# Attention scores of two heads in float32r parts on two row tiles, with the scaling of queries and keys moved to ScalarE and GpSimd

## The chip, the cores and the metric

One core of a Trainium2 chip runs the kernel. The metric is the device time of one execution in microseconds. PE is TensorE's matmul stream, PEld its weight loads, DVE VectorE, ACT ScalarE, POOL GpSimd, SP the engine that issues most DMAs. PSUM has eight banks of 512 float32 columns on 128 partitions.

## What is computed

A mixture-of-experts layer, an attention layer and the same expert layer again, each behind a layer norm and a residual. The input is 16 batches of 1024 tokens of width 256. The change touches the attention alone:

```python
q = x @ W_q; k = x @ W_k; v = x @ W_v
latent_kv = (k + v) @ W_down_kv
k_rec, v_rec = latent_kv @ W_up_k, latent_kv @ W_up_v      # 16 heads of 16 numbers
scores = einsum('bhqd,bhkd->bhqk', qh, k_rec) / sqrt(256)
scores = scores * exp(-0.01 * |t_q - t_k|)
out = softmax(scores) @ v_rec                              # then @ W_o, and the residual
```

Each score is wanted in about float32 precision. The decay factors into one factor of the query's place and one of the key's, so each query and key is kept in two variants `v`, scaled up and down; which one is used depends on the side of the diagonal. The diagonal 128x128 blocks are handled apart.

## The kernel before, in words

**The stages.** `Moe` runs as m1 up to about 1100 us, `Attention` to about 5200 us, `Moe` as m2 to the end. Inside the attention one list, `plan` (made by `order`, L783), gives the order of the work of every engine. Each engine walks through it and does its own share of an item, strictly in that order; semaphores tie them together.

**Pairs and steps.** The 16 heads of 16 batches make 128 pairs of heads. Every pair has eight steps, so there are 1024. One `step` item carries two jobs. Its *score* job (PE L1166) computes one eighth of the scores of a pair that is a step and a half ahead, rows as queries, only so that DVE can take their maxima: DVE reads 512 columns a time at L1456, or, in the one step of eight that has the diagonal blocks, multiplies and takes maxima of 128-column blocks at L1451. Its *turn* job (PE L1175, with the diagonal block added by a float32 transpose at L1179) computes the same scores transposed, keys as partitions, with the row maximum subtracted by extra rows of the contraction; ACT takes the exponential (L1379). The `W` item after it (PE L1315) multiplies the exponentials of the step before by the values, in float32, in four column tiles of the array at once; it needs PSUM bank 4 alone.

**Precision.** A float32 number is cut into three bf16 parts, 16 rows each, and six products of parts are stacked along the contraction: 96 rows, and 99 with the maximum's three parts. So queries and keys of one head (`qst`, `kst`) fill 96 of 128 rows, and the two heads of a pair are computed one after the other. A unit is 512 columns of one head. `score_pieces` and `turned_pieces` say that a unit is one matmul of 512 columns or is cut in narrower ones: where one changes from the up to the down variant, other weights are needed.

**PSUM.** Score units use banks 0 to 3 in turn (`bank[z % 4]`, a wait for the read of unit z-4). Turned units use banks 5 to 7 in turn (`turns[a % 3]`): unit `a` waits until ACT has taken unit a-3, `w.wait_ge(*self.taken.at(a - 2))`. The order of a step is score, turn, score, turn, score, turn, score, turn, one unit each.

**Making the parts.** For batches 1 to 15 `unit_order` (L900) spreads eight `project` items of the next batch over the steps, six steps each (each `None` in it lets one step pass): PE multiplies (L1223, L1226) into a score bank, DVE scales twice from it (L1554, `qs`), ACT casts the first part (L1352, `pt`), POOL subtracts it (L1654), ACT casts the second part three steps later, POOL makes the third, and SP sends them to DRAM (L1099). Two pairs ahead of its scores SP stacks them from DRAM (L1112, L1114). For batch 0, before the steps, DVE does POOL's part (L1428).

**The maximum.** After the last score step of a pair DVE makes `m` (L1460, L1465). POOL subtracts it from the diagonal blocks of one head (`sub`, L1694). One step later PE transposes `m` (`mturn`, L1239), DVE cuts it in three parts there (L1473 to L1479), SP sends them to DRAM and back (L1119, L1123) into rows 96 to 98 of `qst`; POOL's second `sub` is issued. The pair's first turn job comes a few steps after.

**Other work in the steps.** Between a step and its `W` lie, where due: gathers of the next batch by POOL (L1616, one indirect DMA for each), their adds (L1623, L1625), centring (L1647), transposes, the projections, the normalisation, the output product, and the routing for the second expert layer.

The step as issued by PE:

```python
for hh in range(2):
    for u in range(2):
        if score:
            scores(2 * score[0] + hh, score[1], u, z)
            z += 1
        if turn:
            turned(*turn, 1 - hh, u)
```

## Time and profile before

| | us |
|---|---|
| median of 3 runs | 6096.72 (6094.89 to 6100.33) |
| profiled execution, its own time | 6089.75 |
| its span | 6087.9 |

| engine | busy us | share of the span | instructions |
|---|---|---|---|
| PE | 5464.5 | 90% | 35920 |
| PEld | 3250.2 | 53% | 35920 |
| DVE | 4595.6 | 75% | 14385 |
| ACT | 3298.0 | 54% | 6581 |
| POOL | 2829.2 | 46% | 2873 |

Busy time is the union of the instructions' records. A PE record lasts from the start of the first column to the end of the last result, so it overlaps the next one; the time between the starts of two neighbouring records is what one takes of the stream. A merged row of a timeline gives the start, the length of the whole group and its count. The granted clock of TensorE was 0.962 of full speed over the span.

### The profile page before, as it was taken

What the parts mean: (1) busy time and instruction counts of PE and PEld (TensorE: products, weight loads), DVE (VectorE), ACT (ScalarE), POOL (GpSimd) and SP (SyncE); (2) the same over time, 40 slices, a digit from 0 to 9 for tenths busy, and PEclk for the clock granted to TensorE, in tenths of its full rate; (3) what the DMA queues carried; (4) which work ended last, traced back from release to release, by engine and by line L of the source; (5) the groups of instructions that cost most, each with busy time, mean ns of one, the idle gap of its engine ahead of it and who ended that gap; (6) DMA issues with size and microseconds to landing.
All of it is one profiled execution on the core that took longest, in us unless ns stands there. A gap on an engine that the chain in (4) does not pass through costs nothing.

```text
span 6087.9 us, 114753 instructions
## 1 busy us (share of the span) xinstructions
PE 5464.5 (90%) x35920; PEld 3250.2 (53%) x35920; DVE 4595.6 (75%) x14385; ACT 3298.0 (54%) x6581; POOL 2829.2 (46%) x2873
## 2 busy tenths in 40 slices
PE   4449999388999999999999999999999998699996
PEld 4448888233444444444444444444444444588775
DVE  6545555477888888888888888888888896556775
ACT  1114444245666666666666666666666666344332
POOL 5650000253647557566475564664755422301455
PEclk9999999679999999999999999999999999799998
DMA  4433333443545555445455455554554543434776
GB/s 153 149 106 107 105 105 104 130 97 86 132 96 125 113 108 121 106 113 124 100 119 117 102 123 106 118 119 99 125 110 104 109 82 81 129 105 138 215 224 205
DMA packets 538507, 731.84 MB, mean 120 GB/s; under 512 B 80280, under 2 KB 454208, under 8 KB 537920
## 3 DMA queue, kind: packets, MB, share of 16 engines
q1 hardware_dynamic: 488768, 590.22, 40.0%
q0 software_dynamic: 49152, 134.28, 7.5%
q8 instruction: 309, 5.06, 0.4%
q14 instruction: 278, 2.28, 0.1%
HBM read 426.70 MB, written 297.53 MB: 119 GB/s over the span
## 4 chain that ended last, share of the span: by engine, by line
PE 77%; DVE 9%; issue 4%; another core or an unknown queue 3%; ACT 2%; POOL 2%; SPq 1%; DMA 1%; POOLq 0%; ACTq 0%; DVEq 0%
PE psum L1315 15%; PE psum L1166 15%; PE psum L396 12%; PE psum L1175 12%; PE psum L413 6%; PE psum L1179 3%; PE psum L1291 2%; DVE at_mx L1456 2%; PE psum L404 2%; PE psum L385 2%; PE psum L1223 2%; ACT at_P L1379 1%; PE psum L1275 1%; PE psum L1211 1%
## 5 line engine op out<-in xcount | busy, mean ns | idle before, releaser
L1379 ACT ACTIVATE at_P<-psum 128x512 f32<-128x512 f32 x4096 | 2131.6, 603 | 1103.7 <-PE psum L1175 575.1
L1456 DVE TENSOR_REDUCE at_mx<-psum 128x4 f32<-128x512 f32 x3584 | 2220.5, 681 | 289.5 <-PE psum L1166 260.8
L1166 PE MATMUL psum<-at_kst,at_qst 96*128 96x128 bf16 (+3 forms) x7168 | 1602.1, 294 | 52.0 <-DVE at_mx L1456 28.4
L1175 PE MATMUL psum<-at_qst,at_kst 99*128 99x512 bf16 (+3 forms) x5120 | 1467.4, 319 | 96.8 <-ACT at_P L1379 88.6
L1166 PEld LDWEIGHTS psum<-at_kst,at_qst 96*128 96x128 bf16 x7168 | 616.9, 99 | 1328.5 <-DVE at_mx L1456 521.3
L1315 PE MATMUL psum<-at_P,at_V 128*17 128x512 f32 x8192 | 1097.1, 608 | 0.0
L1694 POOL TENSOR_TENSOR at_Sd<-at_Sd,at_m 128x1024 f32<-128x1024 f32 x256 | 484.1, 1897 | 884.0 <-DVE at_m L1465 883.3
L1175 PEld LDWEIGHTS psum<-at_qst,at_kst 99*128 99x128 bf16 x5120 | 491.0, 98 | 247.5 <-ACT at_P L1379 122.7
L1179 PE MATMUL psum<-at_ident,at_Sd 128*128 128x128 f32 x2048 | 565.9, 276 | 0.0
L1451 DVE CUSTOM_DVE_ANT_0 at_Sd<-psum,at_Dm 128x128 f32<-128x128 f32 x2048 | 444.7, 286 | 142.6 <-PE psum L1166 83.7
L699 POOL DMA_INDIRECT m2Y<-ys,m2yi x256 | 248.7, 971 | 562.7 <-ACT m2X L456 484.0
L396 PE MATMUL psum<-m2wgu,m2xgT 128*128 x1728 | 457.5, 400 | 13.2 <-issue 10.3
L396 PE MATMUL psum<-m1wgu,m1xgT 128*128 x1584 | 413.8, 396 | 0.5 <-issue 0.5
L1654 POOL TENSOR_TENSOR at_qs<-at_qs,at_pt 128x1024 f32<-128x1024 f32 x120 | 256.0, 2133 | 255.2 <-ACT at_pt L1352 253.5
L396 PEld LDWEIGHTS psum<-m2wgu,m2xgT 128*128 128x128 f32 x1728 | 307.6, 190 | 75.6 <-issue 24.8
L1654 POOL TENSOR_TENSOR at_pt<-at_qs,at_pt 128x1024 bf16<-128x1024 f32 x120 | 256.0, 2134 | 164.9 <-ACT at_pt L1352 163.2
L658 POOL DMA_INDIRECT xs<-m1X,m1idx x256 | 248.7, 972 | 163.8 <-DVE m1idx L500 90.7
L1179 PEld LDWEIGHTS psum<-at_ident,at_Sd 128*128 128x128 f32 x2048 | 290.6, 142 | 55.7 <-issue 0.7
L1352 ACT ACTIVATE at_pt<-at_qs 128x1024 bf16<-128x1024 f32 x256 | 273.4, 1069 | 69.8 <-DMA parts<-at_pt 41.7
L1315 PEld LDWEIGHTS psum<-at_P,at_V 128*17 128x17 f32 x8192 | 136.8, 95 | 325.8 <-issue 317.7
L1604 POOL MEMSET at_half<- 128x8 f32 x1 | 0.1, 104 | 666.4 <-issue 666.4
L611 DVE TENSOR_TENSOR m1X<-m1X,psum 128x256 f32<-128x256 f32 x264 | 111.2, 421 | 263.0 <-ACT m1X L446 263.0
(267 smaller groups left out, 8194.9 us busy)
## 6 DMA issues: line engine op xcount, KB each, us to landing
parts<-at_pt SPq DMA_DIRECT2D x768, 128.0 KB
at_qst<-parts SPq DMA_DIRECT2D x768, 128.0 KB
at_kst<-parts SPq DMA_DIRECT2D x128, 384.0 KB
m2X<-xs SPq DMA_DIRECT2D x288, 128.0 KB
ys<-m2X SPq DMA_DIRECT2D x288, 128.0 KB
m1X<-xs SPq DMA_DIRECT2D x264, 128.0 KB
ys<-m1X SPq DMA_DIRECT2D x264, 128.0 KB
at_kst<-parts SPq DMA_DIRECT2D x128, 256.0 KB
```

The lines of the kernel that those rows point to most:

```text
L396: ins = e.matmul(gu, self.xgT[:, j % 3, p, 128 * (k // 3):128 * (k // 3) + 128], self.wgu[q][:, k // 3, bass.ds(expert[j] * 512, 512)], st ...
L413: ins = e.matmul(bank[6 + i % 2][:, 0:D], self.hT[:, i % 2, p, 128 * (k // 3):128 * (k // 3) + 128], self.wdn[q][:, k // 3, bass.ds(expert ...
L1166: ins = e.matmul(bank[z % 4][:, col - 512 * u:col - 512 * u + ln], self.qst[0:96, s, side, 128 * t:128 * t + 128], self.kst[0:96, s, 1 - s ...
L1175: ins = e.matmul(turns[a % 3][:, q0 - 512 * qh:q0 - 512 * qh + ln], self.kst[0:99, s, side, 128 * kb:128 * kb + 128], self.qst[0:99, s, 1 ...
L1179: ins = e.transpose(turns[a % 3][:, 128 * (kb % 4):128 * (kb % 4) + 128], self.Sd[:, (2 * p + hh) % 4, kb, :], self.ident[:])
L1315: ins = e.matmul(V[c:c + 17, :], self.V[:, b % 2, kb, 2 * (p % 8) + hh, :], self.P[:, self.p_slot(p, kb, hh) % NP, 512 * qh:512 * qh + 512 ...
L1352: e.activation(self.pt[:, j % 2, c], self.qs[:, i % 2], ACT.Copy).then_inc(self.part_hi.sem, 1)
L1379: e.activation(self.P[:, i % NP, 512 * qh:512 * qh + 512], turns[a % 3], ACT.Exp).then_inc(self.taken.sem, 1)
L1451: ins = e.tensor_tensor_reduce(self.Sd[:, (2 * p + hh) % 4, 4 * u + t, :], of[:, t], self.Dm[:], 1.0, LOWEST, ALU.mult, ALU.max, accum_out ...
L1456: e.tensor_reduce(self.mx[:, p % 2, hh, 8 * o + 4 * u:8 * o + 4 * u + 4], of, op=ALU.max, axis=AX.X).then_inc(self.s_read.sem, 1)
L1654: e.tensor_tensor(pt[:, j % 2, 2] if c else self.qs[:, i % 2], self.qs[:, i % 2], pt[:, j % 2, c], ALU.subtract).then_inc(self.part_lo.sem, 1)
L1694: e.tensor_tensor(sd, sd, self.m[:, p % 2, 8 * hh:8 * hh + 8].rearrange("p (t o) -> p t o", o=1).to_broadcast([128, 8, 128]), ALU.subtract ...
```

## The change

Queries, keys and maxima are cut into two float32r parts instead of three bf16 parts. Three products of parts make 48 rows a head (50 with the maximum's two parts), so the two heads of a pair lie in rows 0 to 63 and 64 to 127, and each matmul is issued twice in a row, once for each half of the array's rows, into different banks. Score units are now 1024 columns (512 of each head) in a ring of two; DVE reads 1024 columns with one instruction. Turned units keep the ring of three banks but are filled two at a time. For batches 1 to 15 the projection goes into a turned bank, ACT copies it out, POOL scales it (two instructions, a new item `scale`), ACT casts one part, POOL subtracts once. The maximum is cut into parts by POOL (a new item `msplit`, three small instructions) ahead of `sub`; PE transposes the parts, and DVE copies the result. The core of the diff:

```diff
-        self.qst, self.kst = sb("qst", [99, 2 * NS, 2, S], BF16), sb("kst", [99, 2 * NS, 2, S], BF16)
+        self.qst, self.kst = sb("qst", [128, NS, 2, S], F32R), sb("kst", [128, NS, 2, S], F32R)
...
             if score and z % 8 == 7:
-                yield ("max", score[0])
+                yield from (("max", score[0]), ("msplit", score[0]))
                 yield ("sub", 2 * score[0] + 1)
...
         for i in range(8):
-            yield from (("project", b, i), None, ("cast", b, i, 0), None, ("rest", b, i, 0))
+            yield from (("project", b, i), None, ("scale", b, i), None, ("cast", b, i), None, ("rest", b, i))
             if i:
                 yield ("send", b, i - 1)
-            yield from (None, None, ("cast", b, i, 1), None, ("rest", b, i, 1), None)
+            yield from (None, None, None)
...
+    def halves(self, kb):
+        return (1 - kb // 4, kb // 4)
...
-                for c in range(3):
+                for c in range(2):
                     for v in range(2):
                         dst = self.parts[b % 2, of, 8 * hf:8 * hf + 8, c, :, v, 512 * ch:512 * ch + 512]
...
-                for c, (r0, r1) in enumerate(((0, 3), (3, 5), (5, 6))):
-                    for r in range(r0, r1):
-                        e.dma_start(qd[16 * r:16 * r + 16], src[0, h:h + 2, c].rearrange("h d v t -> d h v t")).then_inc(done, 16)
-                for r0, n in ((0, 3), (48, 2), (80, 1)):
-                    e.dma_start(kd[r0:r0 + 16 * n], src[1, h:h + 2, 0:n].rearrange("h c d v t -> (c d) h v t")).then_inc(done, 16)
+                for hh in range(2):
+                    r = 64 * hh
+                    for dst, of, c0, c1 in ((qd[r:r + 32], 0, 0, 2), (qd[r + 32:r + 48], 0, 0, 1),
+                                            (kd[r:r + 16], 1, 0, 1), (kd[r + 16:r + 48], 1, 0, 2)):
+                        e.dma_start(dst, src[of, h + hh, c0:c1].rearrange("c d v t -> (c d) v t")).then_inc(done, 16)
...
+        def scores(p, o, u, z):
+            s = p % NS
+            w.wait_ge(*self.stacked[s].at(128 * (p // NS + 1)))
+            w.wait_ge(*self.s_read.at(z - 1))
+            done = [None, None]
             for col, t, key, ln, side in self.score_pieces(o):
                 if col // 512 == u:
+                    for hh in range(2):
+                        r, c = 64 * hh, 512 * hh + col - 512 * u
+                        done[hh] = e.matmul(ring[z % 2][:, c:c + ln], self.qst[r:r + 48, s, side, 128 * t:128 * t + 128],
+                                            self.kst[r:r + 48, s, 1 - side, key:key + ln], start=True, stop=True)
...
+        def turned(p, kb, qh):
+            s, a = p % NS, self.unit["T", p, kb, 1, qh]
+            w.wait_ge(*self.m_rows[s].at(64 * (p // NS + 1)))
+            w.wait_ge(*self.taken.at(a - 1))
+            done = [None, None]
             for q0, ln, side in self.turned_pieces(kb, qh):
+                for hh in (1, 0):
+                    r, c = 64 * hh, q0 - 512 * qh
+                    done[hh] = e.matmul(turns[(a + 1 - hh) % 3][:, c:c + ln], self.kst[r:r + 50, s, side, 128 * kb:128 * kb + 128],
+                                        self.qst[r:r + 50, s, 1 - side, q0:q0 + ln], start=True, stop=True)
+            for hh in (1, 0):
+                if qh == kb // 4:
+                    w.wait_ge(*self.shifted.at(2 * p + 2 - hh))
+                    done[hh] = e.transpose(turns[(a + 1 - hh) % 3][:, 128 * (kb % 4):128 * (kb % 4) + 128], self.Sd[:, (2 * p + hh) % 4, kb, :], self.ident[:])
+                done[hh].then_inc(self.filled.sem, 1)
...
-                for hh in range(2):
-                    for u in range(2):
-                        if score:
-                            scores(2 * score[0] + hh, score[1], u, z)
-                            z += 1
-                        if turn:
-                            turned(*turn, 1 - hh, u)
+                for u in range(2):
+                    if score:
+                        scores(*score, u, z)
+                        z += 1
+                    if turn:
+                        turned(*turn, self.halves(turn[1])[u])
...
+            if kind == "project" and at[0]:
+                j = 8 * at[0] + at[1]
+                w.wait_ge(*self.parts_out[j % 2].at(64 * (j // 2)))
+                e.activation(self.pt[:, j % 2, 1, 0].bitcast(F32), of, ACT.Copy).then_inc(self.taken.sem, 1)
             if kind == "cast":
-                b, i, c = at
+                b, i = at
                 j = 8 * b + i
-                w.wait_ge(*(self.part_lo.at(self.part_at(b, i, 0) + 1) if c else self.s_taken("project", b, i)))
+                w.wait_ge(*(self.scaled.at(j - 7) if b else self.s_taken("project", b, i)))
...
+            if kind == "scale":
+                b, i = at
+                j, ch = 8 * b + i, i % 2
...
+                w.wait_ge(*self.result("project", b, i))
+                w.wait_ge(*self.part_lo.at(j - 1))
+                for v in range(2):
+                    ins = e.tensor_tensor(self.qs[:, i % 2, v], pt[:, j % 2, 1, 0].bitcast(F32), self.decay[:, v, 512 * ch:512 * ch + 512], ALU.mult)
+                ins.then_inc(self.scaled.sem, 1)
```

## Rows read from the trace of the kernel before

**Rows 1.** Busy time by engine (PE, PEld, DVE, ACT, POOL; clock, DMA share, GB/s), attention's steps.

```profile
1258.00:5155.00 3897.00, 3741.76 (x25750) 1793.44 (x25749) 3288.42 (x10230) 2565.17 (x4727) 2204.95 (x2165) 0.97 0.49 109
```

**Rows 2.** The value product's line: shortest/median/longest ns, first and last start.

```profile
L1315 PE MATMUL psum<-at_P,at_V x8192: 592/603/1061, 1258.3 to 5154.4; 128*17 128x512 f32 x200
```

**Rows 3.** Timeline of one plain step (start, length in us; one row may merge several).

```profile
4404.42 2.48 DVE L1456 TENSOR_REDUCE at_mx<-psum 128x4 f32<-128x512 f32 x4 [0.67 <-PE psum L1166]
...
4405.16 0.33 PE L1175 MATMUL psum<-at_qst,at_kst 99*128 99x384 bf16 x1
...
4405.32 0.27 PE L1179 MATMUL psum<-at_ident,at_Sd 128*128 128x128 f32 x1
...
4405.43 0.38 PE L1166 MATMUL psum<-at_kst,at_qst 96*128 96x512 bf16 x1
...
4405.65 0.38 PE L1175 MATMUL psum<-at_qst,at_kst 99*128 99x512 bf16 x1
...
4405.96 1.05 PE L1315 MATMUL psum<-at_P,at_V 128*17 128x512 f32 x8
...
4406.94 0.10 PEld L1166 LDWEIGHTS psum<-at_kst,at_qst 96*128 96x128 bf16 x1 [0.85 <-issue]
```

**Rows 4.** Timelines: ACT starts on what it waited for from PE; PE on ACT's.

```profile
2587.85 0.38 PE L1175 MATMUL psum<-at_qst,at_kst 99*128 99x512 bf16 x1
...
2588.33 2.06 ACT L1379 ACTIVATE at_P<-psum 128x512 f32<-128x512 f32 x4 [2.05 <-PE psum L1175]
...
2604.29 2.06 ACT L1379 ACTIVATE at_P<-psum 128x512 f32<-128x512 f32 x4 [6.09 <-remote]
...
2604.94 0.61 PE L1175 MATMUL psum<-at_qst,at_kst 99*128 99x512 bf16 x1 [4.72 <-ACT at_P L1379]
```

**Rows 5.** Timelines: float32r in m1, 256 columns (L413) and 512 (L396); bf16, 128 columns.

```profile
802.45 0.77 PEld L413 LDWEIGHTS psum<-m1wdn,m1hT 128*128 128x128 f32 x6
...
803.26 1.09 PE L396 MATMUL psum<-m1wgu,m1xgT 128*128 x4
...
2598.38 0.40 PE L1166 MATMUL psum<-at_kst,at_qst 96*128 96x128 bf16 x4
```

**Rows 6.** Groups by form: PE's pieces of 128 columns (busy, mean ns, idle before).

```profile
L1166 PE MATMUL psum<-at_kst,at_qst 96*128 96x128 bf16 x3072 | 430.7, 222 | 0.0
...
L1175 PE MATMUL psum<-at_qst,at_kst 99*128 99x128 bf16 x1024 | 226.0, 221 | 6.9 <-ACT at_P L1379 6.9
```

**Rows 7.** POOL's groups in the attention's steps.

```profile
L1694 POOL TENSOR_TENSOR at_Sd<-at_Sd,at_m 128x1024 f32<-128x1024 f32 x254 | 480.3, 1897 | 865.5 <-DVE at_m L1465 864.8
...
L1654 POOL TENSOR_TENSOR at_qs<-at_qs,at_pt 128x1024 f32<-128x1024 f32 x120 | 256.0, 2133 | 255.2 <-ACT at_pt L1352 253.5
...
L1598 POOL TENSOR_TENSOR at_O<-at_OH 128x16 bf16<-128x16 f32 x60 | 13.1, 219 | 5.0
```

**Rows 8.** POOL's waits in the attention's steps (us in total, times, longest).

```profile
POOL at_qs L1654 <- ACT at_pt L1352: 253.5, 48, 20.7
```

**Rows 9.** Timelines: a cast by ACT, and POOL's subtraction that follows it.

```profile
3329.09 1.05 ACT L1352 ACTIVATE at_pt<-at_qs 128x1024 bf16<-128x1024 f32 x1
...
3341.45 2.14 POOL L1654 TENSOR_TENSOR at_qs<-at_qs,at_pt 128x1024 f32<-128x1024 f32 x1
```

**Rows 10.** DVE's groups: the scaling.

```profile
L1554 DVE TENSOR_TENSOR at_qs<-psum,at_decay 128x512 f32<-128x512 f32 x240 | 153.7, 681 | 50.0 <-PE psum L1223 26.1 <-PE psum L1226 23.9
```

**Rows 11.** Timelines: the maximum of one pair made, subtracted, transposed.

```profile
4407.24 0.17 DVE L1465 TENSOR_TENSOR at_m<-at_mab 128x16 f32<-128x16 f32 x1
...
4407.50 1.90 POOL L1694 TENSOR_TENSOR at_Sd<-at_Sd,at_m 128x1024 f32<-128x1024 f32 x1 [8.49 <-DVE at_m L1465]
...
4408.71 0.09 PEld L1239 LDWEIGHTS psum<-at_ident,at_m 128*16 128x16 f32 x1
```

**Rows 12.** PE's waits in the attention's steps: the stacks' landing.

```profile
PE psum L1166 <- DMA at_kst<-parts: 3.9, 2, 2.2
```

**Rows 13.** ACT's casts, whole execution, with what they waited for.

```profile
L1352 ACT ACTIVATE at_pt<-at_qs 128x1024 bf16<-128x1024 f32 x256 | 273.4, 1069 | 69.8 <-DMA parts<-at_pt 41.7
```

More of the change, by code:

```diff
@@ L905, in unit_order @@
                 yield from (("project", 0, i), ("project", 0, i + 1))
-                for c in range(2):
-                    yield from (("cast", 0, i, c), ("cast", 0, i + 1, c), ("rest", 0, i, c), ("rest", 0, i + 1, c))
+                yield from (("cast", 0, i), ("cast", 0, i + 1), ("rest", 0, i), ("rest", 0, i + 1))
                 yield from (("send", 0, i), ("send", 0, i + 1))
@@ L967, in number @@
         for item in self.plan:
-            if item[0] in ("project", "mturn", "norm", "out", "r_logits", "r_rank"):
+            if item[0] in ("mturn", "norm", "out", "r_logits", "r_rank") or item[0] == "project" and not item[1]:
                 self.s_unit[item] = z
@@ L977, in number @@
                 p, kb = item[2]
-                for hh in (1, 0):
-                    for qh in range(2):
+                for qh in self.halves(kb):
+                    for hh in (1, 0):
                         self.unit["T", p, kb, hh, qh] = len(self.unit)
@@ L1310, in tensor @@
                 w.wait_ge(*self.ou_copied.at(p))
-                for hh in (1, 0):
-                    for qh in range(2):
+                for qh in self.halves(kb):
+                    for hh in (1, 0):
                         w.wait_ge(*self.result("T", p, kb, hh, qh))
@@ L1402, in vector @@
         last, z = None, 0
+        ring = [ps[:, 1024 * i:1024 * i + 1024] for i in range(2)]
         for kind, *at in self.plan:
@@ L1441, in vector @@
                 p, o = at[0]
[L1442 to L1447 removed]
+                for u in range(2):
+                    of = ring[z % 2].rearrange("p (h b k) -> p h b k", h=2, k=128)
+                    z += 1
+                    w.wait_ge(*self.s_filled.at(2 * z))
+                    if o == self.DIAG:
+                        for hh in range(2):
                             if p >= 2:
```

208 lines of the change are left out of this document (99 added, 109 removed).

## The prediction

> **What bounds the kernel now.** I read the busy times first. In the attention's 3897 us PE has work in flight for 3742, DVE for 3288, ACT for 2565, POOL for 2205 [rows 1]: PE leads, DVE isn't far. The value product shows the beat: 8192 records, eight a step, so 1024 steps over 1258.3 to 5154.4 us, 3.80 us each [rows 2]. Next comes a plain step, one with no other work in it. From one value product to the next it is four score and four turned units, 0.22 us from start to start at 512 columns (4405.43 to 4405.65), 384 columns 0.16, a transpose 0.11, then the value product, whose first load is 0.31 after the last turned unit's start (0.22 of columns and 0.09 of gap) and is followed by the next load 0.98 later [rows 3]. For both heads (0.22 + 0.16 + 0.11 + 0.22 + 0.22) x 2 = 1.86, 1.88 with the seams of the pieces; 1.88 + 0.09 + 0.98 = **2.95 us**, and nothing in it waits. The other 0.85 us of the mean step is work laid between the steps (projections, output product, transposes, routing) and stalls. DVE does its four reads in 2.48 us at a spacing of (2.48 - 0.68) / 3 = 0.60 [rows 3], inside the 2.95.
>
> **PE's new step.** If the halves of the array run at once, a unit pair costs the stream what one unit did. Float32r with 512 columns starts every (1.09 - 0.40) / 3 = 0.23 us [rows 5]. The score and turned work falls from 1.88 to 0.23 x 3 + 0.17 + 0.22 for two transposes, 1.08: 0.8 us a step, 820 us in all, if nothing else sets the beat.
>
> But the turned units keep three banks and now take two at once. A pair waits until the *first* exponential of the pair before is done; before, a unit waited only for the third back. The first pair of a step (T0) goes from its start to ACT's start in 0.48 us and from that start to PE's release in 0.65 [rows 4], so the second pair (T1) starts **1.13 us after T0**, and in this gap PE has only the second score pair (0.23) and T0's own columns (0.23). The order of a new step: value product to next load 0.98, S0 0.23, T0 to T1 1.13, T1 0.17, transposes 0.22, gap and value product again. A gap of 0.09 stands where the array goes between whole and column tiles [rows 3]. Whether it also goes between row tiles and the whole array (ahead of the transposes) no row shows: 0 to 0.09, I take 0.09, as the one kind of switch seen. Sum: 0.98 + 0.23 + 1.13 + 0.17 + 0.09 + 0.22 + 0.09 = 2.91. A float32r load is 0.12 long by its spacing, (0.77 - 0.19) / 5 [rows 5], against bf16's 0.05; behind the value product S0's can't be hidden, 0 to 0.12, I take 0.05. **New plain step 2.96 against 2.95**: x1024, +10 us. Bounds: 2.82 without drain and load, -130 us; 3.08, with a second head's load of 0.12 in series too, +130. Extra work lies between T1's exponentials and the value product, outside the gap, so it adds to the new step as to the old.
>
> The Trainium skill (TensorEngine Tiling, Key Properties) says that changing the tiling mode drains the engine. By that rule the gap ahead of the transposes is real; the sum would be 90 us lower without it.
>
> **Narrow pieces.** Pieces of 128 columns start every (0.40 - 0.22) / 3 = 0.06 us in bf16 [rows 5]. There are 3072 + 1024 in both heads [rows 6], so 1.5 + 0.5 pairs a step; all but half the score ones (those in the gap) are on the path, 1.25. No row has float32r narrower than 256; with 256 it starts every 0.12, the load's own spacing [rows 5]. Nearest row: 0.12, +0.06 x 1.25 x 1024 = **+78 us**. Bounds: 0, and a quarter of the float32 value product's 0.87 for 512 columns, 0.22: +200.
>
> **Scaling.** DVE loses 240 instructions, 154 us [rows 10], two of four read starts a step and the cutting of the maxima: all off the path, 0, because in plain steps it already ends inside the beat. The cover is PE's 2.96; its two reads of 1024 columns take at most 2.40, as much as four of 512 by their spacing. ACT exchanges 120 casts of 1.07 for 120 copies of 0.60: 0, ACT idles.
> The new wait is ACT's: its cast now stands one step behind POOL's `scale` (2.13 us of work [rows 7]), where before it stood one step behind DVE and then three behind POOL. Behind the cast in ACT's queue are the exponentials, and PE's T1 waits for those. POOL is often late: of 120 first subtractions only 48 waited for ACT [rows 8], and one came 11.3 us after the cast's end (3330.14 to 3341.45 [rows 9]), behind gathers. ACT comes to the new cast one mean step, 3.8 us, after POOL may begin, so scale hides when POOL is less than 3.8 - 2.1 = 1.7 us behind. The row's subtraction stood one step later in the list, so it tells of 11.3 - 3.8 = 7.5 us behind, and of a wait of 7.5 - 1.7, about 6. My estimate is one such wait a batch and, with the gathers still about, one of half its size for the neighbour, less 0.5 each that ACT has in hand: 6 + 3 - 1 = 8 us x 15 batches = **+120 us**; bounds 0 and twice that.
>
> **Maxima.** Three POOL instructions of 0.22 and waits of 0.08 [rows 7, 11] come ahead of PE's `mturn`: 0.08 + 0.9 = 1.0 us behind `m`'s end (4407.41); PE came 1.3 behind it [rows 11]. Hidden, 0; if DVE runs later, up to 0.3 x 128 = 40. POOL's `sub` comes 0.9 later, steps ahead of its use: 0.
>
> **DMAs.** A pair's stack is 8 issues for 9 with the same bytes; PE waited 3.9 us for it in all [rows 12]: 0. A projection's parts are 4 x 256 KB for 6 x 128: a third more. They are hidden in the steps; in batch 0's prologue ACT waited 41.7 us for them [rows 13], and a third more (14) stands against one cast and one subtraction less for each of eight items (about 10): 0.
>
> **Sum.** +10 + 78 + 120 = +208. On the profiled execution's 6089.75 that is 6298; the median lies 7 above, so **6305 us**.
>
> **Rivals.** *The row tiles don't overlap, or only their loads do.* Then S0, T0 and T1 double on the path: +0.23 + 0.23 + 0.17 = 0.63 x 1024 = 645, about 6950. For it: no row shows two row tiles. Against it: eight records of column tiles run in 1.05 us where each is 0.60 long [rows 3]. Chance 0.08.
> *Slower still by POOL:* every late subtraction stalls the exponentials, 2 x 120, with narrow pieces at 0.22: 6305 + 120 + 122 = 6550. Chance 0.15.
> *Faster: the drain and load are free.* The place is the gap between T0 and T1. With a plain step of 2.82 (-130), narrow pieces at bf16's pace (0) and POOL in time (0 to 60): about 6000. It decides from a plain step of 2.95 - 198 / 1024 = 2.76 if the other two terms stay, or from any below 2.95 if they fall away. For it: DVE is lighter by 154 us and more, and comes out of the step with the diagonal sooner. Chance 0.15.
> *PE's whole gain shows.* A rule by which it would: the exponentials keep up, and the beat is PE's 2.95 - 0.8 = 2.15, or DVE's 3288 - 154, about 3.1 ms of work; the stage then takes some 3300 for 3897, and the kernel about 5500. It needs that T1 doesn't wait, which the code's wait excludes. Chance 0.03.
> The Trainium skill (TensorEngine Tiling, Theoretical Speedup) gives up to twice the speed for a contraction of 64 or less; that rule would bring this case. Its section PSUM Bottleneck, that tiling doesn't speed up the reading of PSUM, is what the 1.13 us of rows 4 show.
> *No difference*, within 0.2% (12 us, about what a measurement of this kernel can tell): the three terms cancel. Chance 0.04.
> The forecast's own case has 0.55.
>
> **Numbers.** The range takes in the step's bounds and the faster case's centre nearly: low 6060 (all of the step's -130 and half the scaling), high 6640 (6305 + 120 + 122, and some of the serial loads' 120). Outside are the serial tiles and the whole gain. Faster 0.15 + 0.03 = 0.18, same 0.04, slower 0.78.
>
> **What would show it.** In plain steps: start to start of the value products near 2.95; the two heads' matmuls of a pair starting within some 10 ns, with the second pair of turned units 1.1 us behind the first and its wait named ACT L1379's; PE's busy share lower, at the same length. ACT's casts waiting for POOL's scale, some 150 us in all. Float32r pieces of 128 columns starting 0.12 apart. DVE with at least 154 us less. The forecast is wrong if plain steps take under 2.8 us, if the second head starts 0.23 behind the first, or if the casts don't wait.

## The result, and the profile after

| | before | after |
|---|---|---|
| median of 8 runs, us | 6096.35 (6089.60 to 6101.14) | 6899.28 (6878.08 to 6912.78) |
| profiled execution, its own time | 6089.75 | 6895.03 |
| its span | 6087.9 | 6893.1 |
| granted clock over the span | 0.962 | 0.893 |
| PE busy, share of the span | 5464.5, 90% | 5652.6, 82% |
| DVE busy | 4595.6 | 4252.8 |

The changed kernel takes **1.131 times as long** (95% interval 1.130 to 1.133), 803 us more. The forecast was 6305 in a range of 6060 to 6640: the sign was right, the size was not, and the time lies outside the range.

**Nearly all of it lies in the attention's steps.** They took 3897 us [rows 1] and now take 4693, 796 more. The value product's starts (answering to rows 2) and the busy times of its stretch (rows 1; the columns are PE, PEld, DVE, ACT, POOL, clock, DMA share, GB/s):

```profile
L1329 PE MATMUL psum<-at_P,at_V x8192: 592/604/1061, 1258.0 to 5950.9; 128*17 128x512 f32 x200
```

```profile
1258.00:5951.00 4693.00, 3930.80 (x25750) 1888.70 (x25749) 2954.92 (x7837) 2619.39 (x4727) 2369.77 (x2666) 0.87 0.43 97
```

The mean step is 4.58 us for 3.81. PE has as many instructions as before. DVE has 333 us less work, and the kernel is no faster for it. The clock of the stage fell from 0.97 to 0.87. TensorE ran at one of two levels, 2.4 and 1.2 GHz, so twice (1 - clock) is the share of a stretch at the lower one: 234 us before, **1220 us after**. The clock's line of the two pages, 40 slices of the span, of the kernel before and then of the changed one, shows where:

```profile
PEclk9999999679999999999999999999999999799998
```

```profile
PEclk9999997779889898888989889897888899799998
```

**A plain step of the changed kernel**, by its timeline (answering to rows 3 and 4):

```profile
2302.11 1.05 PE L1329 MATMUL psum<-at_P,at_V 128*17 128x512 f32 x8
...
2303.09 0.56 PE L1170 MATMUL psum<-at_kst,at_qst 48*128 48x128 f32 x4
...
2303.49 0.39 PE L1183 MATMUL psum<-at_qst,at_kst 50*128 50x512 f32 x2
...
2303.72 2.36 DVE L1475 TENSOR_REDUCE at_mx<-psum 128x8 f32<-128x1024 f32 x2 [1.74 <-PE psum L1170]
2303.72 0.39 PE L1170 MATMUL psum<-at_kst,at_qst 48*128 48x512 f32 x2
2304.01 1.09 ACT L1396 ACTIVATE at_P<-psum 128x512 f32<-128x512 f32 x2 [1.20 <-PE psum L1183]
...
2304.66 0.44 PE L1183 MATMUL psum<-at_qst,at_kst 50*128 50x384 f32 x2 [0.55 <-ACT at_P L1396]
...
2305.03 0.44 PE L1188 MATMUL psum<-at_ident,at_Sd 128*128 128x128 f32 x2
...
2305.40 1.05 PE L1329 MATMUL psum<-at_P,at_V 128*17 128x512 f32 x8
...
2306.39 0.50 PE L1170 MATMUL psum<-at_kst,at_qst 48*128 48x512 f32 x2
...
2306.72 0.40 PE L1183 MATMUL psum<-at_qst,at_kst 50*128 50x512 f32 x2
```

Read it from start to start. A pair of 512 columns is two records in 0.39 us, and the next pair starts 0.23 after it (2303.49, 2303.72): the two halves of the array do run at once. The second turned pair stands 1.17 behind the first (2304.66), and its wait is named, the exponentials of L1396. This step takes 3.29, with one seam (a piece of 128 columns) in its first score pair. A first score pair without one goes to the next pair in 0.33 (2306.39 to 2306.72) for 0.40 with one (2303.09 to 2303.49); so 3.23 without. The waits in the stage, in us, times and longest:

```profile
POOL at_mp L1715 <- DVE at_m L1484: 1310.7, 127, 29.9
...
PE psum L1183 <- ACT at_P L1396: 712.6, 955, 12.8
...
ACT at_pt L1370 <- POOL at_qs L1668: 245.8, 71, 11.6
```

PE's wait for the exponentials is now in nearly every step. Before the change it was (view of the waits):

```profile
PE psum L1175 <- ACT at_P L1379: 88.6, 53, 6.4
```

The third row above is ACT's cast behind POOL's `scale`.

**One such late cast, and what it sets off.** Timeline of the changed kernel; POOL first waits 8.08 us for DVE's maximum:

```profile
2306.68 0.26 POOL L1715 TENSOR_SCALAR at_mp<-at_m 128x16 fp32r<-128x16 f32 x1 [8.08 <-DVE at_m L1484]
...
2307.55 1.90 POOL L1725 TENSOR_TENSOR at_Sd<-at_Sd,at_m 128x1024 f32<-128x1024 f32 x1
...
2309.41 1.90 POOL L1634 TENSOR_TENSOR at_xT<-at_xT,at_gab 128x1024 f32<-128x1024 f32 x1
...
2311.38 2.34 POOL L1636 TENSOR_TENSOR at_XR<-at_XR,at_xT 128x1024 f32<-128x1024 f32 x1
2313.68 2.48 POOL L1668 TENSOR_TENSOR at_qs<-at_pt,at_decay 128x512 f32<-128x512 f32 x2
...
2316.20 1.06 ACT L1370 ACTIVATE at_pt<-at_qs 128x1024 fp32r<-128x1024 f32 x1 [6.47 <-POOL at_qs L1668]
2317.16 1.07 ACT L1396 ACTIVATE at_P<-psum 128x512 f32<-128x512 f32 x2
...
2317.79 0.79 PE L1183 MATMUL psum<-at_qst,at_kst 50*128 50x128 f32 x4 [7.08 <-ACT at_P L1396]
...
2319.25 1.91 PE L1329 MATMUL psum<-at_P,at_V 128*17 128x512 f32 x8
...
2324.32 1.91 PE L1329 MATMUL psum<-at_P,at_V 128*17 128x512 f32 x8
```

`scale` stands in POOL's list behind the maximum's parts, `sub` and one `add` item of two instructions (a multiplication and an addition). The cast waits 6.47 us for `scale`, and PE waits 7.08. The same stretch in windows of 10 us:

```profile
2296.00:2306.00 10.00, 8.43 (x64) 3.64 (x62) 7.29 (x9) 6.56 (x13) 2.34 (x8) 1.00 0.11 36
2306.00:2316.00 10.00, 4.17 (x37) 1.94 (x29) 7.08 (x13) 2.66 (x5) 9.06 (x8) 0.85 0.15 50
2316.00:2326.00 10.00, 7.96 (x41) 3.41 (x41) 2.96 (x6) 5.28 (x9) 8.78 (x12) 0.50 0.69 209
```

In the second window PE was busy 4.17 of 10 us; in the third it had work again and ran at 1.2 GHz, clock 0.50. The step from 2319.25 to 2324.32 takes 5.07 us at that level, about 1.8 more than its like at full clock. So such a wait is paid twice: once as idle time, once in the slower steps behind it.

### The profile page after: what moved, and what is told of

It reads as the page before. It is cut to its first block, busy times and chain, and to the rows that moved or that the text cites. A ratio compares the mean times of both kernels' runs of the same rounds, so it can differ in the third digit from the quotient of the medians.

```text
span 6893.1 us, 112553 instructions
## 1 busy us (share of the span) xinstructions
PE 5652.6 (82%) x35920; PEld 3355.6 (49%) x35920; DVE 4252.8 (62%) x11962; ACT 3346.2 (49%) x6573; POOL 2994.9 (43%) x3377
## 4 chain that ended last, share of the span: by engine, by line
PE 52%; POOL 10%; ACT 8%; issue 5%; DVE 5%; DMA 1%; SPq 1%; another core or an unknown queue 1%; ACTq 0%; POOLq 0%; DVEq 0%
PE psum L1329 13%; PE psum L1183 9%; ACT at_P L1396 7%; PE psum L1170 6%; PE psum L396 6%; PE psum L1188 5%; DVE at_mx L1475 3%; PE psum L413 3%; POOL at_Sd L1725 2%; POOL at_qs L1668 2%; POOL at_xT L1627 2%; PE psum L1306 2%; PE psum L1248 2%; PE psum L1235 1%; POOL at_XR L1636 1%
## 5 line engine op out<-in xcount | busy, mean ns | idle before, releaser
L1396 ACT ACTIVATE at_P<-psum 128x512 f32<-128x512 f32 x4096 | 2223.1, 594 | 1565.0 <-PE psum L1183 1062.3
L1475 DVE TENSOR_REDUCE at_mx<-psum 128x8 f32<-128x1024 f32 x1792 | 2109.0, 1219 | 1158.6 <-PE psum L1170 1102.0
L1183 PE MATMUL psum<-at_qst,at_kst 50*128 50x512 f32 (+3 forms) x5120 | 975.6, 412 | 733.1 <-ACT at_P L1396 712.6
L1170 PEld LDWEIGHTS psum<-at_kst,at_qst 48*128 48x128 f32 x7168 | 676.0, 211 | 1143.6 <-issue 588.8
L1170 PE MATMUL psum<-at_kst,at_qst 48*128 48x128 f32 (+3 forms) x7168 | 1086.0, 373 | 53.4 <-DVE at_mx L1475 29.3
L1183 PEld LDWEIGHTS psum<-at_qst,at_kst 50*128 50x128 f32 x5120 | 497.7, 208 | 1090.1 <-ACT at_P L1396 1053.1
L396 PE MATMUL psum<-m2wgu,m2xgT 128*128 x1728 | 461.8, 403 | 15.8 <-issue 12.0
L396 PE MATMUL psum<-m1wgu,m1xgT 128*128 x1584 | 415.9, 398 | 0.4 <-issue 0.4
L1668 POOL TENSOR_TENSOR at_qs<-at_pt,at_decay 128x512 f32<-128x512 f32 x240 | 301.2, 1278 | 198.4 <-ACT at_pt L1364 179.8
L1674 POOL TENSOR_TENSOR at_pt<-at_qs,at_pt 128x1024 fp32r<-128x1024 f32 x120 | 283.4, 2362 | 162.0 <-ACT at_pt L1370 161.4
L396 PEld LDWEIGHTS psum<-m2wgu,m2xgT 128*128 128x128 f32 x1728 | 310.1, 191 | 79.5 <-issue 27.7
L396 PEld LDWEIGHTS psum<-m1wgu,m1xgT 128*128 128x128 f32 x1584 | 280.3, 189 | 49.3 <-issue 1.2
L1627 POOL DMA_INDIRECT at_xT<-ys,at_yib x248 | 245.3, 989 | 111.6 <-issue 63.1
L413 PE MATMUL psum<-m2wdn,m2hT 128*128 x1728 | 279.5, 298 | 14.7 <-DVE m2hT L620 14.0
```

Source lines behind the costliest of these rows:

```text
L396: ins = e.matmul(gu, self.xgT[:, j % 3, p, 128 * (k // 3):128 * (k // 3) + 128], self.wgu[q][:, k // 3, bass.ds(expert[j] * 512, 512)], st ...
L413: ins = e.matmul(bank[6 + i % 2][:, 0:D], self.hT[:, i % 2, p, 128 * (k // 3):128 * (k // 3) + 128], self.wdn[q][:, k // 3, bass.ds(expert ...
L1170: done[hh] = e.matmul(ring[z % 2][:, c:c + ln], self.qst[r:r + 48, s, side, 128 * t:128 * t + 128], self.kst[r:r + 48, s, 1 - side, key:ke ...
L1183: done[hh] = e.matmul(turns[(a + 1 - hh) % 3][:, c:c + ln], self.kst[r:r + 50, s, side, 128 * kb:128 * kb + 128], self.qst[r:r + 50, s, 1 ...
L1396: e.activation(self.P[:, i % NP, 512 * qh:512 * qh + 512], turns[a % 3], ACT.Exp).then_inc(self.taken.sem, 1)
L1475: e.tensor_reduce(self.mx[:, p % 2, :, 8 * o + 4 * u:8 * o + 4 * u + 4], of, op=ALU.max, axis=AX.X).then_inc(self.s_read.sem, 1)
```

## Experiments

Each has a ratio to the kernel before, timed beside it. "Counted over the trace" means taken from the start of one value product to the next in all 1024 steps, with the clock's own records. Where two kernels are compared, the difference of their ratios is turned into us with 6096. The last two columns are of the stage from the first value product to the last: its granted clock, and the time at 1.2 GHz, 2 x (1 - clock) x length (the clock's two digits leave it open by 40 to 50 us).

| | ratio, 95% interval | stage us | clock | us at 1.2 GHz |
|---|---|---|---|---|
| before | 1 | 3897 | 0.97 | 234 |
| after | 1.131 (1.130 to 1.133) | 4693 | 0.87 | 1220 |
| 1 VectorE scales | 1.090 (1.087 to 1.093) | 4457 | 0.90 | 891 |
| 2 score pair twice | 1.134 (1.131 to 1.137) | 4733 | 0.87 | 1231 |
| 3 value product between | 1.226 (1.218 to 1.232) | 5306 | 0.79 | 2228 |
| 4 before, wait one unit nearer | 1.031 (1.028 to 1.034) | 4101 | 0.98 | 164 |
| 5 one more seam | 1.149 (1.140 to 1.159) | 4786 | 0.85 | 1436 |
| 6 = 1, second score pair four times | 1.096 (1.091 to 1.101) | 4452 | 0.96 | 356 |
| 7 = 1, filler on the whole array | 1.075 (1.072 to 1.078) | 4340 | 0.97 | 260 |
| 8 = 1, value product in the gap | 1.043 (1.040 to 1.046) | 4168 | 0.92 | 667 |
| 9 after, filler of 7 | 1.108 (1.103 to 1.113) | 4558 | 0.93 | 638 |
| 10 = 8, filler | 1.109 (1.100 to 1.117) | 4533 | 0.94 | 544 |
| 11 after, cast two steps later | 1.139 (1.135 to 1.143) | 4748 | 0.86 | 1329 |
| 12 = 11, order of 8 | 1.091 (1.083 to 1.100) | 4437 | 0.88 | 1065 |
| 13 = 11, copy in its own buffer | 1.104 (1.101 to 1.108) | 4574 | 0.88 | 1098 |
| 14 = 13, order of 8 | 1.063 (1.059 to 1.067) | 4276 | 0.91 | 770 |

**1. The scaling back on VectorE.** The projection goes into the score ring, and DVE scales twice from it; ACT's copy and POOL's `scale` are gone.

```diff
-            yield from (("project", b, i), None, ("scale", b, i), None, ("cast", b, i), None, ("rest", b, i))
+            yield from (("project", b, i), None, ("cast", b, i), None, ("rest", b, i))
...
-            if kind == "project" and not at[0]:
+            if kind == "project":
...
                 e.tensor_tensor(self.qs[:, i % 2, v], of, self.decay[:, v, 512 * ch:512 * ch + 512], ALU.mult)
```

> The changed kernel with one part undone: for batches 1 to 15 the projection goes into a score unit again and DVE scales it twice (no copy by ACT, no scale by POOL); ACT casts it and POOL subtracts once as in the change. Theory P (ACT's cast waits behind a late POOL; 246 us of such waits, and the long stalls let TensorE's clock fall): ACT's wait for POOL's scale is gone, the mean step falls from 4.59 to 4.2 to 4.35 us, total 6500 to 6650, while plain steps stay at 3.29. If POOL's lateness costs only what I forecast (120 us): 6780. If it costs nothing and the gap of the turned pairs with the clock is all: within 50 us of 6899, or slower, since DVE gets 154 us back.

It gives back 0.0416 of the ratio, **254 us**: the upper end of the theory's range (1.0898 of 6096 is 6643), and twice what the forecast had. PE's longest wait for the exponentials falls from 12.8 to 4.0; the number of waits stays (view of the waits in the stage):

```profile
PE psum L1182 <- ACT at_P L1385: 490.6, 954, 4.0
```

So the long waits come from the scaling's new chain; the short ones, about one a step, don't. 547 us over the kernel before are left.

**2. The second score pair issued twice**, between the first and the second turned pair.

```diff
-            for col, t, key, ln, side in self.score_pieces(o):
+            for col, t, key, ln, side in self.score_pieces(o) * (1 + u):
```

> The changed kernel with the second score pair of each step issued twice into the same place (a quarter more score and turned columns than needed, no other change). It lies in the gap in which PE waits for the exponentials (0.7 us), so by the loop theory plain steps stay at 3.29 us. Theory C (the fallen clock, 1200 us at 1.2 GHz against 200 before, is caused by PE's idle gaps and itself costs 300 to 500 us): with more work in flight the granted clock rises towards 0.95 and the total falls to 6400 to 6700. If the clock falls only because of the long stalls behind POOL, it stays near 0.89 and the total within 60 us of 6899. If row-tile work is on the path after all: 7100 or more.

+0.0024, 15 us, with the intervals overlapping; on the path the added 0.23 us a step would be 236. The stretch between the turned pairs has room: there PE isn't the limit. The other half of the expectation, that more work in flight lifts the clock, did not come true here: it stayed at 0.87. That it falls only for the long stalls, as the expectation has it for this outcome, doesn't follow: experiment 7 and the count of its falls further down speak against it.

**3. The value product between the turned pairs**, and the scores behind them.

```diff
-                for u in range(2):
-                    if score:
+                if turn:
+                    turned(*turn, self.halves(turn[1])[0])
+                    weigh(*divmod(8 * turn[0] + turn[1] - 1, 8))
+                    turned(*turn, self.halves(turn[1])[1])
+                if score:
+                    for u in range(2):
                         scores(*score, u, z)
                         z += 1
-                    if turn:
-                        turned(*turn, self.halves(turn[1])[u])
```

> The changed kernel with PE's order inside a step changed: first turned pair, value product of the step before, second turned pair with transposes, then both score pairs. Theory L (the second turned pair waits 1.17 us after the first for the exponential that frees its bank, and nothing fills that gap): the value product, 0.98 us, now fills it; plain steps fall from 3.29 to 2.85 to 2.95 us, the clock rises, total 6250 to 6450. If the gap isn't the cause, the step stays at 3.3 or grows by one more change of tiles (0.09): 6900 to 7000.

A miss as a whole, and a hit in the plain steps. These took 2.86 us for 3.29, since 0.98 us of work now fills the gap; but the kernel is slower by 574 us. With both score pairs at the end of the step, what comes next into the score banks waits for DVE (L1272 transposes the maxima, L1308 what the value product summed up; view of the waits):

```profile
PE psum L1272 <- DVE at_mx L1483: 157.6, 126, 1.8
PE psum L1308 <- DVE at_mx L1483: 135.0, 126, 1.8
```

These two are 293 us, and the clock fell to 0.79, 1000 us more at 1.2 GHz. Counted over the trace, the mean step that was wholly at full clock is 4.02 us for 3.95: as far as these steps tell, the waits ate up what the plain steps had won, and most of the loss goes with the clock. An order of PE can't be judged by its plain step.

**4. The kernel before, with the turned unit's wait for the exponentials one unit nearer**, as a pair's wait is.

```diff
-            w.wait_ge(*self.taken.at(a - 2))
+            w.wait_ge(*self.taken.at(a - 1))
```

> The kernel before with one thing changed: a turned unit waits until the exponential two units back is done, not three, so that one bank of three stays unused. Theory L: T0 to T2 can't be under 0.48 + 0.65 = 1.13 us, where it is about 0.93 now; plain steps go from 2.95 to about 3.15, total 6250 to 6400, with the clock a little lower. If the banks' ring doesn't matter: within 20 us of 6096.

This puts the ring's part alone into the old kernel: **+3.1%, 190 us**, plain steps of 3.21 for 2.95. Timeline of one:

```profile
2057.81 0.38 PE L1175 MATMUL psum<-at_qst,at_kst 99*128 99x512 bf16 x1
...
2058.29 2.22 ACT L1379 ACTIVATE at_P<-psum 128x512 f32<-128x512 f32 x4 [2.82 <-PE psum L1175]
...
2058.94 0.39 PE L1175 MATMUL psum<-at_qst,at_kst 99*128 99x512 bf16 x1
```

From the first turned unit to the third 1.13 us, as the prediction worked out for the pairs; and the clock stays at 0.98, where the expectation had it a little lower. In the old order PE's gaps are short: it waited for the exponentials 91 times, 120.5 us in all (53 times and 88.6 us without the edit).

**5. One more seam**: the first score pair's piece of 512 columns cut in 128 and 384, 1009 more matmuls in all, or 505 pairs.

```diff
-                if z > a:
+                if z - a == 512 and c0 == 0:
+                    out += [(a, t, key + a - col, 128, side), (a + 128, t, key + a - col + 128, 384, side)]
+                elif z > a:
```

> The changed kernel with one more cut: in the first score unit of a step, a piece that is 512 columns wide is issued as 128 and 384 columns (four of eight steps; same result). The forecast priced a float32r piece of 128 columns at 0.12 us, so 0.06 more than in bf16; one plain step of the changed kernel shows the first score pair at 0.39 us where the whole one takes 0.23. If the seam costs 0.16 us: plain steps of those four phases go from 3.29 by way of unseamed ones to 3.29 in all, total +60 to +100, 6960 to 7000. If the seam costs 0.06: +30. If it is hidden: 0.

+0.0177, 108 us, by the intervals between about 50 and 165. The seam itself costs 0.06 to 0.07 us (0.40 for 0.33 in the plain steps above), 30 us for 505. The rest isn't in the seams; 216 us more at 1.2 GHz at 0.35 us lost in each (below) would be 76. That a small edit gets its price tripled by the clock is inferred from these two numbers, not shown by a run of its own.

**6. Kernel 1 with the second score pair four times.**

```diff
+            for col, t, key, ln, side in self.score_pieces(o) * (1 + 3 * u):
```

> DVE scales as in e1_dve_scale (6663 us, clock 0.915), and the second score pair of each step is issued four times, which fills the 0.7 us gap with row-tile columns. Theory C1 (any columns keep the clock up): clock over 0.95, total 6450 to 6600 though nothing is saved. Theory C2 (columns in row tiles with 48 rows don't hold the clock, or the falls come from the steps with stalls and other work between them): clock within 0.02 of 0.915, total 6650 to 6750, plain steps 3.29 to 3.35.

Against kernel 1 +0.0061, 37 us, with the intervals overlapping, for 10600 more matmuls: no difference is shown. The clock did rise, with 535 us fewer at 1.2 GHz, as the first theory had it, and nothing came of it. The plain step stayed, but not every step has room for the copies: of the eight steps from a pair's first value product on the seventh, the longest in the mean, grew from 5.30 to 6.21 us over its 128 times, counted over the traces, some 115 us. That this and other such steps took up all that the clock gave is inferred.

**7. Kernel 1 with a filler**: one float32 matmul of 256 columns on the whole array, ahead of the second score pair, into the bank that this pair overwrites. Its result is never read.

```diff
+                        if u:
+                            w.wait_ge(*self.s_read.at(z - 1))
+                            e.matmul(ring[z % 2][:, 0:256], self.ident[:], self.decay[:, 0, 0:256], start=True, stop=True)
                         scores(*score, u, z)
```

> DVE scales as in e1_dve_scale, and ahead of the second score pair PE multiplies 128 rows by 256 columns in float32 on the whole array into the place that the pair overwrites (0.43 us and two more changes of tiles, 0.09 each, in the 0.7 us gap). If work on the whole array holds the clock where row tiles don't: clock over 0.95 and total 6450 to 6600. If neither does: within 0.02 of 0.915 and 6650 to 6800. Plain steps stay at 3.29 to 3.35 either way.

**Work that nobody needs made the kernel faster**: -0.0152 against kernel 1, 93 us, the intervals apart. Timeline of a plain step with it, 3.25 long as without:

```profile
2099.32 1.05 PE L1325 MATMUL psum<-at_P,at_V 128*17 128x512 f32 x8
...
2100.64 0.40 PE L1182 MATMUL psum<-at_qst,at_kst 50*128 50x512 f32 x2
...
2100.97 0.70 PE L1309 MATMUL psum<-at_decay,at_ident 128*128 128x256 f32 x2
...
2101.60 0.50 PE L1169 MATMUL psum<-at_kst,at_qst 48*128 48x512 f32 x2
...
2101.82 0.18 PEld L1182 LDWEIGHTS psum<-at_qst,at_kst 50*128 50x128 f32 x2
2101.94 0.33 PE L1182 MATMUL psum<-at_qst,at_kst 50*128 50x384 f32 x2
...
2102.57 0.62 PE L1325 MATMUL psum<-at_P,at_V 128*17 128x512 f32 x4
```

It lies wholly in the gap between the turned pairs (first pair at 2100.64, loads of the second at 2101.82). The stage's clock rose from 0.90 to 0.97, the level of before. Counted over the traces, the steps themselves didn't get shorter: the median of those wholly at full clock went from 3.45 to 3.67 us, since not every step has the gap. So the gain lies in the time at 1.2 GHz, not in shorter steps. The kernel is still 455 us slower than before, with the clock and the scaling's long waits out of the way; what is left is PE's order, the seams and the filler's own cost, which this run doesn't separate.

**8. Kernel 1 with the value product of the step before between first turned pair and second score pair.**

```diff
+                        if not u:
+                            weigh(*divmod(8 * turn[0] + turn[1] - 1, 8))
```

> DVE scales as in e1_dve_scale, and PE's order in a step is first score pair, first turned pair, value product of the step before, second score pair, second turned pair with transposes. The value product fills the gap, and the score pairs stay apart, so that other users of the score ring wait less for DVE than in e3_w_between. Loop theory: from the second turned pair to the next first one 1.5 us (transposes are between), from the first to the second 1.7: plain steps 3.15 to 3.25. Total 6500 to 6650 if the clock holds at 0.915; over 6700 if a shorter step lowers it as in e3_w_between (0.832).

The best of all, 1.043, 287 us better than kernel 1 and below the range expected for it. Its plain step is 3.04 (timeline):

```profile
2104.21 1.05 PE L1204 MATMUL psum<-at_P,at_V 128*17 128x512 f32 x8
...
2105.19 0.50 PE L1169 MATMUL psum<-at_kst,at_qst 48*128 48x512 f32 x2
...
2105.53 0.34 PE L1182 MATMUL psum<-at_qst,at_kst 50*128 50x384 f32 x2
...
2105.80 0.44 PE L1187 MATMUL psum<-at_ident,at_Sd 128*128 128x128 f32 x2
...
2106.17 0.51 PE L1169 MATMUL psum<-at_kst,at_qst 48*128 48x512 f32 x2
...
2106.82 0.50 PE L1182 MATMUL psum<-at_qst,at_kst 50*128 50x512 f32 x2
...
2107.25 0.66 PE L1204 MATMUL psum<-at_P,at_V 128*17 128x512 f32 x4
```

The gap of 1.17 is filled, and a smaller one opens on its other side: the next first turned pair (2106.82) waits for the exponentials of the second (2105.53), 1.29 later. It is still 0.09 over the old step and at a lower clock.

**9. The changed kernel with the filler of 7.**

> The changed kernel (POOL scales) with the float32 filler of e7_dve_full in the gap. The clock theory: the filler took 114 us off where DVE scales (6663 to 6549, clock 0.915 to 0.957). Here the clock stood at 0.893 and 1200 us of the steps ran at 1.2 GHz, so it should take off at least as much: 6650 to 6780, clock over 0.93. If the falls here are made by the stalls behind POOL and not by PE's thin work, the filler can't stop them: 6870 to 6950.

-0.0233, **142 us off the changed kernel** by a matmul whose result nobody reads; 582 us fewer at 1.2 GHz. As in 7, the median step wholly at full clock grew, from 3.45 to 3.68 us.

**10. Kernel 8 with a filler of 128 columns** at the same place in the list.

> e8_dve_order with a filler of 128 float32 columns on the whole array ahead of the second score pair (0.21 us and two changes of tiles; no gap is left there, so a plain step grows from 3.04 to about 3.3). Full clock gives back at most 642 us at half speed, some 200 net: 6330 to 6500. If the clock weighs more than the filler's 1024 x 0.25: under 6355.

+0.0657, 401 us, far over the expected range: plain steps of 3.46 for 3.04, 0.42 x 1024 = 430. Where there is no gap, the filler stands on the path, and the clock's rise from 0.92 to 0.94 doesn't pay for it.

**11. The changed kernel with the cast three steps behind `scale`.** The list alone is changed; an item still takes six steps.

```diff
-            yield from (("project", b, i), None, ("scale", b, i), None, ("cast", b, i), None, ("rest", b, i))
+            yield from (("project", b, i), None, ("scale", b, i), None, None, None, ("cast", b, i), None, ("rest", b, i))
...
-            yield from (None, None, None)
+            yield None
```

> The changed kernel with only the list changed: ACT's cast comes three steps behind POOL's scale, not one (the six steps of an item stay). Theory P: ACT then hardly waits for POOL (under 60 us of 246), the long stalls go, and the total falls by about what e1_dve_scale got (236): 6640 to 6720. If e1's gain came from POOL's and ACT's smaller load and not from the one step of room: over 6820.

A miss: nothing gained, 45 us lost. ACT's cast waits for POOL only twice, but the send goes out later too, and ACT's *copy* waits for it (view of the waits):

```profile
ACT at_pt L1364 <- DMA parts<-at_pt: 217.4, 50, 11.9
...
ACT at_pt L1370 <- POOL at_qs L1668: 12.9, 2, 10.6
```

**12. Kernel 11 with the order of 8.**

> POOL scales with three steps of room as in e11_cast_later, and the value product lies between the turned pairs as in e8_dve_order, so DVE is 154 us lighter than there and other users of the score ring come sooner. Expected 6250 to 6380, at or below e8's 6355; the kernel before stays ahead. If POOL's lateness still reaches ACT: over 6450.

-0.0474 against 11, 289 us, as much as the order gave kernel 1. At 6651 us it is in the part of the expectation where POOL's lateness still reaches ACT.

**13. Kernel 11 with a buffer of its own for the copy**, so that neither wait is left.

```diff
-                w.wait_ge(*self.parts_out[j % 2].at(64 * (j // 2)))
-                e.activation(self.pt[:, j % 2, 1, 0].bitcast(F32), of, ACT.Copy)
+                if j >= 9:
+                    w.wait_ge(*self.scaled.at(j - 8))
+                e.activation(self.cp[:], of, ACT.Copy)
```

> The changed kernel with the scaling still on ScalarE and POOL, but with neither wait in ScalarE's queue: the projection's copy has a buffer of its own, so it no longer waits for the send out of `pt`, and the cast stands three steps behind POOL's `scale`, not one. Theory (the 236 us that the scaling on VectorE gave back are ScalarE's waits, for POOL in the change as it is, for the send in the kernel with the late cast, each of which holds the exponentials, then PE, then the clock): ScalarE's waits for POOL's scale and for the sends fall below 30 us each, the longest wait of PE for the exponentials falls from 12.8 towards 5 us, the clock rises to about 0.91, and the time lies near the kernel with the scaling on VectorE: 6660 to 6740. Rival (the price is the turned bank that a projection takes out of the ring of three, and ScalarE's copy ahead of exponentials, not the waits): the time stays at 6850 to 6950 with the waits gone.

-0.0272 against the changed kernel: 166 of the 254 us that the scaling costs. The wait for the sends is gone, that for `scale` is 13.1 us, PE's longest wait for the exponentials 6.6. The time is at the upper end of the theory's range, and a new wait says why (view of the waits):

```profile
PE psum L1171 <- DMA at_kst<-parts: 76.9, 21, 5.3
```

The parts leave two steps later, and the stacks land too late for the scores that need them.

**14. Kernel 13 with the order of 8.**

> The same, with PE's order in which the value product of the step before fills the gap between the first and the second turned pair. With the scaling on VectorE this order gave 6356; with the scaling on ScalarE and POOL and the cast late, 6651. If ScalarE's waits made that difference of 295 us, this kernel is at 6340 to 6420. If it was the turned bank and the copy in ScalarE's queue, it stays at 6600 to 6680. Neither theory has it below the kernel before, 6096: the loads behind a wait and the narrow pieces stay.

1.063: between the two theories' times. It lies 124 us over kernel 8, and PE waits 112.8 us for the stacks. Read together, these runs say that the chain from projection to stack is too long on ACT and POOL: its lateness showed at the cast (246 us), the copy (217) or the stacks (77 to 113), according to where the list had the slack. What the turned bank costs that a projection takes was not tried apart.

## Why the prediction was wrong

**The overlap of the row tiles: right.** The prediction had a pair at 0.23 us; it is 0.23, where the two units took 0.44. The two heads' matmuls of a pair mostly start 3 to 4 ns apart, counted over the trace. The Trainium skill (TensorEngine Tiling, Theoretical Speedup) gives up to twice the speed for a contraction of 64 or less, and the trace agrees for the pair. That the time came out close to the 6950 of the rival without overlap is chance; its mechanism is refuted.

**The ring's gap: right in place and size.** T0 to T1 was put at 1.13 and is 1.17, and experiment 4 shows it at 1.13 in the old kernel. The Trainium skill (TensorEngine Tiling, PSUM Bottleneck) says that tiling doesn't speed up the emptying of PSUM. The trace agrees: PE stands still between T0 and T1 until the first exponential is done.

**The plain step: 2.96 forecast, 3.23 measured, above its upper bound of 3.08.** The first failed step is the sentence that S0's load costs 0.05 and that nothing else but a drain of 0.09 is exposed. Against the terms of the sum: S0 to T0 0.33 for 0.23 + 0.05 (+0.05), T0 to T1 1.17 for 1.13 (+0.04), T1 (384 columns) to the transposes 0.37 for 0.17 + 0.09 (+0.11), transposes to value product 0.37 for 0.22 + 0.09 (+0.06); +0.26 in all, up to rounding. Each place is a pair that begins after a wait or after a change of tiling, where nothing ran under which its load could hide. The prediction counted one such place; there are three. Whether a drain or the load makes each gap, no run tells apart. At +0.28 against the old step's 2.95, x1024, this is about 290 us where +10 stood.

**Narrow pieces: right.** 0.06 a seam was forecast and 0.06 to 0.07 measured at full clock; the term of 78 us stands.

**The late cast: right in kind, less than half in size.** Forecast 120 us; experiment 1 gives 254 back. One wait of 6 us a batch was forecast, and 6.47 was found in the stretch shown. But ACT waited 71 times, 245.8 us; a wait then lowers the clock behind it, which wasn't priced. The prediction named gathers as what makes POOL late; the stretch shown has the wait for DVE's maximum (8.08), `sub` and the two instructions of an `add` ahead of `scale`. The maximum's parts, costed at 0, are 0.9 us of that chain, and `scale` took 2.48 us for the 2.13 forecast.

**TensorE's clock: not in the sum at all.** This is the second failed step, a term put at nothing without a reason: rows 1 show 0.97, and the sum takes it that this would stay. It fell to 0.87. From the step at 2319.25, 5.07 us for 3.29 at full clock, each us at 1.2 GHz loses 0.35; 986 us more of it make an estimate of 345 us. A fit over all steps of the changed kernel, each against its like in the other batches and with PE's idle time taken out, gives 0.41, so the estimate is 345 to some 400 us. Counted over the traces, the clock fell 34 times in the stage before and stayed low for 5.8 us in the mean; after the change it fell 78 times and stayed low for 15.4 us. In kernel 1, which has 10 idle stretches of PE over 2 us in the stage for 44 in the changed kernel, PE had no idle stretch over 1.2 us in the 10 us ahead of 53 of 67 falls. So long stalls aren't needed for a fall; short gaps, one in nearly every step, are enough. The Trainium skill (TensorE: Matmul & The Clock Gate, A second HAM failure mode) tells of a kernel that cycles through PSUM banks and stands idle for short times between its groups of matmuls, and whose clock goes down and up for it. The trace agrees: 955 waits in 1024 steps, and a stage clock of 0.87. Experiments 7 and 9 show that the clock is a cause, not a companion: the same kernel with more work for PE in its idle gap is faster by 93 and 142 us, though its steps at full clock are no shorter. How much of the 803 us is the clock's stays an estimate: experiment 6 lifted the clock as well and gained nothing.

**The sum anew.** The steps wholly at full clock, counted over the trace, have a mean of 3.62 us before and 3.95 after: 0.33 x 1024 = 338 (plain step and seams, less DVE's waits that vanished). With 345 for the clock, 683; the 120 left of 803 would be the long waits at ACT themselves (some 65 with 400 for the clock). So, by this reckoning, of the 595 us by which the sum fell short, about 250 are in the step and about 345 in the clock, and the forecast's 120 for the late cast is about what its waits cost without the clock's fall behind them. The parts work on one another, so they can't be had apart exactly: experiment 1 takes out some of the second with the third.

**DMAs and DVE: right.** PE waited 16.6 us for stacks over the whole run for 18.3 before; DVE's 333 us less brought nothing.

**Of what was to show it**: T1 1.1 behind T0, PE's lower share, the casts' waits (246 us for "some 150") and DVE's relief came true; "near 2.95" did not, and that line alone was enough to tell the first failed term. One slip in the prediction's own arithmetic: the parts that it names for the low end of the range lead to about 6105 (6305 - 140 - 60), not 6060. It made no difference to the outcome.

## What to carry to other kernels

A change that cuts PE's work while something else sets the beat doesn't leave PE's speed as it was: count how idle PE becomes, and put a fall of the clock into the range when a gap opens in every step, all the more when stalls stand between. Cost a small matmul that stands behind a wait or a change of tiling with its load beside its columns. Where a helper engine's work moves into the queue of an engine that feeds PE, follow the whole chain to the last reader; moving one wait back only showed the next one here.

## What the runs showed that was not expected

- The filler: a matmul a step of 256 float32 columns whose result is never read took the changed kernel from 1.131 to 1.108 (142 us), and kernel 1 from 1.090 to 1.075.
- After PE stood for 7.08 us the granted clock was 0.50 in the next 10 us with PE busy 7.96 of them, and a step took 5.07 for 3.29.
- Two row tiles' matmuls of 512 columns in float32r, 0.39 us for both, and their loads 0.19 for both: halves of the array overlap in loads as well.
- A float32r pair behind a wait or a change of tiling holds up its successor by about 0.1 us.
- The kernel was 574 us slower with a plain step 0.43 us shorter (experiment 3).
